# Inverse sums expanded on ScalarE, sigmoid through tanh, and one mask matmul for steps of two parts

### What does this kernel compute?

```python
r = sigmoid(xr @ W_r.T); k = xk @ W_k.T
ffn = r * (square(relu(k)) @ W_v.T)          # xr, xk: x mixed with the token before it

a1 = attn(q, k1, v1, causal=True)            # q, k: 96 wide, v: 32 wide, 16 heads
a2 = attn(q, ks, vs, causal=False)           # keys and values of 32 chosen tokens
a3 = attn(q, kw, vw, causal=True)
out = (g[:, 0] * a1 + g[:, 1] * a2 + g[:, 2] * a3) @ w_proj     # g: softmax gate, one per batch

x = x + 0.5 * ffn(layernorm(x)); x = x + attention(layernorm(x)); x = x + 0.5 * ffn(layernorm(x))
```

### Which lines change?

There are three parts. The expansion of the inverse sums with the gate moves from VectorE to ScalarE, as an activation Copy with a per-partition scale. VectorE keeps the reciprocal, which for two of the three uses is issued one slot earlier; ScalarE expands at slots 2, 9 and 14. The sigmoid of both feed-forward places becomes a tanh of half the argument; VectorE adds one in the product, and the factor 0.5 becomes 0.25. In a score step with two parts the two mask matmuls, one behind each part, become one of 256 columns behind both, written to the two last blocks through a strided view.

```diff
@@ score_step, TensorE
                 for a, h, qt, at, w in parts(n):
                     pe.matmul(o[:, at:at + w], qh[:, h * T + qt * 128:h * T + w], (k1h, kwh)[a][:, h * T:h * T + w],
-                              start=True, stop=False)
-                    m = pe.matmul(o[:, at + w - 128:at + w], ident_b[:], mask_b[:], start=False, stop=True)
+                              start=(at == 0), stop=False)
+                ends = [(at + w) // 128 - 1 for a, h, qt, at, w in parts(n)]
+                blocks = o[:].rearrange("p (k q) -> p k q", q=128)
+                if len(ends) == 2:
+                    m = pe.matmul(blocks[:, ends[0]:ends[1] + 1:ends[1] - ends[0], :], ident_b[:],
+                                  mask_b[:, None, :].broadcast_to([128, 2, 128]), start=False, stop=True)
+                else:
+                    m = pe.matmul(blocks[:, ends[0], :], ident_b[:], mask_b[:], start=False, stop=True)
                 m.then_inc(s_s, 1)
@@ make and ffn, ScalarE
-                    act.activation(m_sig[:], bank_of(now, "a_r")[:], ACT.Sigmoid).then_inc(M["sig"], 1)
+                    act.activation(m_sig[:], bank_of(now, "a_r")[:], ACT.Tanh, scale=0.5).then_inc(M["sig"], 1)
-                    act.activation(sig[p][:], bank[4 * p + 1][:], ACT.Sigmoid).then_inc(F["sig"], 1)
+                    act.activation(sig[p][:], bank[4 * p + 1][:], ACT.Tanh, scale=0.5).then_inc(F["sig"], 1)
@@ ScalarE
+            def factors(use, it):
+
+                g = (1, 0, 2)[use]
+                act.wait_ge(s_linv, 3 * it + use + 1)
+                act.activation(rexp[:].rearrange("p (j v) -> p j v", v=VH),
+                               linv[:, :, None].broadcast_to([128, NT * HG, VH]), ACT.Copy,
+                               scale=gb[:, g:g + 1]).then_inc(s_rexp, 1)
+
             def extras(now, n):
                 it = now.it
+                if n == 2 and not now.first:
+                    factors(2, it - 1)
+                if n == 9:
+                    act.wait_ge(s_gb, now.batch + 1)
+                    factors(0, it)
+                if n == 14:
+                    factors(1, it)
@@ make and ffn, VectorE (the same in both places)
-                    dve.tensor_tensor(m_sig[:], bank_of(now, "a_v")[:], m_sig[:], ALU.mult).then_inc(M["gated"], 1)
+                    dve.scalar_tensor_tensor(out=m_sig[:], in0=m_sig[:], scalar=1.0, in1=bank_of(now, "a_v")[:],
+                                             op0=ALU.add, op1=ALU.mult).then_inc(M["gated"], 1)
                     dve.wait_ge(M["gated"], c + 1)
-                    dve.scalar_tensor_tensor(out=xb, in0=m_sig[:], scalar=0.5, in1=xb, op0=ALU.mult,
+                    dve.scalar_tensor_tensor(out=xb, in0=m_sig[:], scalar=0.25, in1=xb, op0=ALU.mult,
                                              op1=ALU.add).then_inc(M["x"], 1)
@@ VectorE
             def factors(use, branch, it):
                 l = lsum[:, branch * NT * HG:(branch + 1) * NT * HG]
                 dve.reciprocal(linv[:], l).then_inc(s_linv, 1)
-                dve.wait_ge(s_linv, 3 * it + use + 1)
-                g = (1, 0, 2)[use]
-                dve.tensor_scalar(rexp[:].rearrange("p (j v) -> p j v", v=VH),
-                                  linv[:, :, None].broadcast_to([128, NT * HG, VH]),
-                                  gb[:, g:g + 1], None, ALU.mult).then_inc(s_rexp, 1)
@@ extras, VectorE
-                if n == 2 and not now.first:
+                if n == 1 and not now.first:
                     dve.wait_ge(s_exp, it * NS)
                     factors(2, 1, it - 1)
...
-                if n == 14:
+                if n == 13:
                     dve.wait_ge(s_exp, it * NS + NS // 2)
                     factors(1, 0, it)
```

More of the change, by code:

```diff
@@ L915, in _ @@
                     move_step(now, n - EV_LAG)
+            factors(2, ITERS - 1)
             act.wait_ge(s_part, 3 * ITERS - 1)
@@ L1275, in extras @@
                     dve.wait_ge(s_l2, it + 1)
-                    dve.wait_ge(s_gb, now.batch + 1)
                     factors(0, 2, it)
@@ L1375, in ffn @@
                     dve.wait_ge(F["v"], b + 1)
-                    dve.tensor_tensor(gated[p][:], bank[4 * p + 3][:], sig[p][:], ALU.mult).then_inc(F["gated"], 1)
+                    dve.scalar_tensor_tensor(out=gated[p][:], in0=sig[p][:], scalar=1.0, in1=bank[4 * p + 3][:],
+                                             op0=ALU.add, op1=ALU.mult).then_inc(F["gated"], 1)
                 for p, b in pair:
@@ L1379, in ffn @@
                     xb = x_all[:, bass.ds(b * T, T)]
-                    dve.scalar_tensor_tensor(out=xb, in0=gated[p][:], scalar=0.5, in1=xb, op0=ALU.mult,
+                    dve.scalar_tensor_tensor(out=xb, in0=gated[p][:], scalar=0.25, in1=xb, op0=ALU.mult,
                                              op1=ALU.add).then_inc(F["x"], 1)
```

### What did one profiled run look like?

How to read it: one execution, slowest core, us unless ns; L and a number is a source line. 1 busy time by engine, 2 the same in 40 slices (tenths; PEclk the granted TensorE clock), 3 DMA queues, 4 the chain that set the end, 5 groups by cost and what they waited for, 6 DMA issues and landing times.

```text
span 1826.2 us, 34608 instructions
## 1 busy us (share of the span) xinstructions
PE 1672.9 (92%) x10784; PEld 1092.3 (60%) x10784; DVE 1313.1 (72%) x3041; ACT 1033.8 (57%) x3041; POOL 213.2 (12%) x231
## 2 busy tenths in 40 slices
PE   2699999999999999899999999999998999999975
PEld 2366665665656656566556666566665666666644
DVE  3477786777767787677867777677776678777767
ACT  2266555665546655465555655466555665565555
POOL 1111111011101111110101110110111011011101
PEclk8799999999999999899999999999999999999988
DMA  2322121222211122112222212112221211222101
GB/s 61 107 57 53 48 69 46 58 60 56 68 50 51 45 69 71 49 46 53 59 61 59 53 48 72 51 47 54 68 69 43 53 51 55 71 60 59 44 1 46
DMA packets 96999, 102.39 MB, mean 56 GB/s; under 512 B 37408, under 2 KB 55072, under 8 KB 96800
## 3 DMA queue, kind: packets, MB, share of 16 engines
q1 hardware_dynamic: 96800, 99.88, 20.8%
HBM read 27.95 MB, written 2.10 MB: 16 GB/s over the span
## 4 chain that ended last, share of the span: by engine, by line
PE 70%; DVE 17%; issue 8%; ACT 2%; SPq 2%; DMA 1%; POOL 0%; DVEq 0%; ACTq 0%; POOLq 0%
PE bank L587 25%; PE bank L602 11%; PE bank L509 8%; PE bank L613 8%; PE bank L505 4%; PE bank L499 4%; DVE negmax L1209 3%; PE bank L589 2%; DVE rexp L1232 2%; DVE probs_t L1223 2%; PE bank L623 1%; PE bank L687 1%; SPq L367 1%; PE bank L634 1%; DVE heads L1177 1%
## 5 line engine op out<-in xcount | busy, mean ns | idle before, releaser
L798 ACT ACTIVATE probs<-bank,negmax 128x256 f32<-128x256 f32 (+3 forms) x1024 | 534.2, 527 | 649.7 <-DVE negmax L1209 482.3
L587 PE MATMUL bank<-heads 96*128 96x128 f32 (+3 forms) x2048 | 720.5, 453 | 18.6 <-DMA heads<-k_out 10.1
L1209 DVE TENSOR_REDUCE negmax<-bank 128x1 f32<-128x128 f32 (+2 forms) x768 | 367.5, 507 | 294.6 <-PE bank L589 286.9
L587 PEld LDWEIGHTS bank<-heads 96*128 96x128 f32 x2048 | 329.0, 193 | 172.8 <-issue 137.4
L602 PE MATMUL bank<-ident,probs 128*128 128x128 f32 x2560 | 393.3, 277 | 12.9 <-ACT probs_t L813 12.5
L602 PEld LDWEIGHTS bank<-ident,probs 128*128 128x128 f32 x2560 | 275.2, 143 | 179.0 <-issue 117.1
L589 PE MATMUL bank<-mask_b,ident_b 128*128 128x128 bf16 x1024 | 227.7, 222 | 0.0
L942 POOL TENSOR_TENSOR heads<-heads 128x512 f32<-128x512 f32 x64 | 81.0, 1266 | 1089.6 <-DVE heads L1177 1089.6
L798 ACT ACTIVATION_READ_ACCUMULATOR probs<-bank,negmax 128x1 f32 x1024 | 204.0, 199 | 0.0
L1223 DVE COPY probs_t<-bank 128x128 f32<-128x128 f32 (+2 forms) x384 | 182.8, 504 | 2.8 <-PE bank L602 2.8
L589 PEld LDWEIGHTS bank<-mask_b,ident_b 128*128 128x128 bf16 x1024 | 100.7, 98 | 105.2 <-issue 64.7
(11 more groups left out here) (207 smaller groups left out, 1939.0 us busy)
## 6 DMA issues: line engine op xcount, KB each, us to landing
heads<-heads SPq DMA_DIRECT2D x768, 64.0 KB, 2.0
wcs_s<-in_wc SPq DMA_DIRECT2D x32, 256.0 KB, 2.9
wcw_s<-in_wc SPq DMA_DIRECT2D x32, 256.0 KB, 2.6
heads<-k_out SPq DMA_DIRECT2D x128, 64.0 KB, 2.0
ksh<-s_out SPq DMA_DIRECT2D x384, 4.0 KB, 1.8
wq_s<-in_wq SPq DMA_DIRECT2D x32, 144.0 KB, 2.4
heads<-m_ck SPq DMA_DIRECT2D x32, 128.0 KB, 2.1
x_all<-in_x SPq DMA_DIRECT2D x8, 256.0 KB, 4.1
```

The source lines that it names most:

```text
L587: pe.matmul(o[:, at:at + w], qh[:, h * T + qt * 128:h * T + w], (k1h, kwh)[a][:, h * T:h * T + w], start=True, stop=False)
L798: m = act.activation(probs[:, p + at:p + at + w], s_bank[S_BANK[n]][:, at:at + w], ACT.Exp, bias=negmax[:, r:r + 1], accum_out=lsum[:, i:i ...
L1209: m = dve.tensor_reduce(negmax[:, r:r + 1], src[:, at:at + w], axis=AX.X, op=ALU.max, negate=True)
```

### What were the times without the change?

| what | value |
|---|---|
| time, median of 3 runs | 1827.86 us (1826.24 to 1829.44) |
| the profiled execution | 1828.04 us, span 1826.2 us |
| TensorE busy | 1672.9 us (92%) |
| VectorE busy | 1313.1 us (72%) |
| ScalarE busy | 1033.8 us (57%) |
| GpSimd busy | 213.2 us (12%) |
| attention stretch, 60 to 1780 us: TensorE busy | 1624.86 of 1720 us, granted clock 0.98 |
| tail, 1780 to 1826 us: TensorE, VectorE, ScalarE busy | 27.18, 36.93, 26.10 us |
| chain that ended last, by engine | PE 70%, DVE 17%, issue 8%, ACT 2%, the rest 3% |
| expansion rexp on VectorE, line 1232 | 96 times, 74.5 us, mean 776 ns |
| mask matmul, line 589 | 1024 times, mean 222 ns; its weight loads 98 ns |
| ScalarE waiting for the maxima negmax | 482.3 us and 166.9 us |
| ScalarE's copies of a 128x512 bank | 587 to 607 ns |

### What was expected?

The prediction took TensorE to bound the attention loop, busy 1624.9 of 1720 us. Savings of 28 + 10 + 1 + 2 = 41 us, less 7 us returning as other waits, gave 1794 us, range 1779 to 1813.

### What happened to the run time?

The edit saved 3.9% of the run time.

| | before | after |
|---|---|---|
| time, median | 1827.05 us (1825.74 to 1829.44) | 1755.97 us (1755.6 to 1759.38) |
| ratio | | 0.9614 (0.9597 to 0.963) |
| span of the profiled execution | 1826.2 us | 1754.3 us |
| TensorE, VectorE, ScalarE busy | 1672.9, 1313.1, 1033.8 us | 1625.9, 1243.4, 1057.6 us |
| attention, from 60 us to 46 us before the end | 1720 us | 1648 us |

The change takes 71 us, far more than the 34 us forecast, and all of it in the attention stretch. The tail keeps its length (56 us from its first matmul to the end of the span in both traces). TensorE's busy time fell by 47 us, although it computes every product and streams every column that it did before.

The account below looks back on a forecast made before the run.

Parts of the forecast that it names:

- the mask term: Two-part score steps: masks keep their columns, so 384 merged steps save a few ns each, 2 us in all.
- The bound: Attention loop: TensorE busy 1624.9 of 1720 us, so only its 95 us idle and what it streams can be won.
- The expansion: Attention loop: on ScalarE, gated sums come about 1 us earlier, saving 28 of TensorE's 33.6 us wait for them.
- Tanh: Shares the exponential's table: 15 loop loads go, saving 10 of 12.5 us waits for ScalarE's moves, plus 1 us in the tail.
- What was to come back as other waits: Three score banks tie TensorE to maxima and exponentials, so 7 us of the saving was taken off.
- The rival, 1850 us: ScalarE's 96 expansions run ahead of needed exponentials, 0.6 us each delaying a bank, no wait saved; chance of slower 0.04.

### Why was the prediction wrong: the size of the mask term, and TensorE's clock?

The prediction was 1794 us, range 1779 to 1813; the change took the kernel from 1827.05 to 1755.97 us, 71 us. The main cause is the merged mask matmul, which the forecast had valued at 2 us: alone it takes 43 us (1784.48 us). Its own stream time is not what it saves; it takes away a loss of 0.055 us in each of 384 steps, most of a second stall behind the loop's jump (8.3 to 1.0 us), and 37.5 of 61.4 us at half clock. The expansion on ScalarE alone takes 32 us (1795.82 us), tanh alone nothing (1827.45 us). 43 and 32 make 75 us against 71 measured together.

- **The bound, "only its 95 us of idle time and what it streams can be won": right on the engine, wrong on what can be won.** TensorE sets the pace, and what took neither its time nor its waits gave nothing. But its busy time fell by 47 us, from 1672.9 to 1625.9 us, with every column still streamed. Time in which it is busy and slow stood in no term.
- **The masks keep their columns, so a merged step was to save a few ns, 2 us in all: wrong, the step that failed most.** I had read one distance only, from a mask matmul to the next matmul, 0.06 us. The next distance shows the loss: 256 score columns took 0.49 us behind a mask matmul and 0.43 us elsewhere. With two separate mask matmuls moved behind both parts, the step fell from 1.04 to 0.98 us as it does with the merged one, and the kernel took 16 us less. In the trace before, a score matmul behind a mask does not start late; the first of its two passes holds the next one up, 0.27 us instead of 0.22 us for 256 columns. Its fp32 weights take 0.19 us to load, and the load starts with the short mask matmul, 0.06 us ahead. That this is why was argued and not tried.
- **Left out: the stalls behind the loop's jump.** In each turn of the loop TensorE stands still for 1.3 to 2.2 us, runs a few matmuls, and before the change stood still again for up to 1.6 us. With the masks merged the second stall shrank from 8.3 us in six turns to 1.0 us; with two masks behind both parts it stayed at 7.4 us. So the order of the masks is not it. The merged mask lets TensorE execute 768 instructions less in the run, 96 in a turn; with waits that do no work put in, 384 instructions more, both stalls grew by 2.8 us together. The instruction queue's packets say how. In every turn of the kernels before and after and of all six experiments, one of 16 KB starts 2.6 to 3.2 us ahead of the first matmul behind the jump and one 0.4 to 1.1 us behind it, and where there is a second stall, it ends 2.9 to 3.6 us behind that matmul and 2.3 to 3.0 us behind the start of that second packet. Up to that stall TensorE had 6 matmul instructions with two masks, in either order, 12 with the merged mask, and 9 with the merged mask and the added waits. So the second stall is what is left of about 3 us after the instructions that TensorE has at hand, and the change doubled these. The profile does not say which engine a packet is for; that these are TensorE's is read from their times, and no run moved the jump's target by itself. The Trainium skill's page "Runtime: NRT & Kernel Launch", section "Instruction fetch mechanics", says that a taken branch out of the fetched window must load its target before it goes on; the packets and stalls at every turn agree.
- **Left out: the clock.** The mean granted clock of 0.98 hid dips to 0.50: in each turn 6.8 us that began between the jump's two stalls or with the second, and 3.4 us behind the longest wait for the sums, 61.4 us in all. At 1.2 GHz a 512-column score matmul took 1.86 us instead of 0.86 us. In the changed kernel 6.8 us are left. Where TensorE would have streamed throughout, half of the 54.6 us that went is won, so 27 us at most. The merged mask alone leaves 23.9 us, the expansion alone 34.1 us and only the second of the two stretches gone, tanh alone all 61.4 us. A wait has no fixed price in clock, however: the 1.77 us wait for the sums was followed by half clock in six of seven cases before and in two of seven with the merged mask alone; the wait of about 1.7 us for ScalarE's moves in none of seven before, in two after the change and in four with the merged mask alone. What decides between them is not shown, so part of what the merged mask gives back in clock may be luck. One whole turn shows stall and clock together: 8.38 us from the query projection behind the jump to the next two-part step became 4.48 us, 3.9 us less, and there are six such turns.
- **The expansion: the mechanism was right, the size not.** VectorE needed 1.52 us beside GpSimd, ScalarE needs 0.71 us beside it, and TensorE's wait fell from 33.6 to 15.6 us, by 18 us and not 28 us: ScalarE comes to the expansion only behind its exponentials, in one case 1.25 us after VectorE's reciprocal was done. But the part is worth 32 us by itself, 15.9 us of waits and, by half of the 27.3 us at half clock that went, about 14 us of clock.
- **Tanh: wrong.** 10 us of waits and 1 us of tail were to go with the table loads. With 24 of 25 loads gone and nothing else changed, the time stayed the same, so they cost nothing. The wait of TensorE for ScalarE's moves, 12.5 us before, was 13.1 us after the change and 12.5 us with tanh alone; in the trace before, one of them ends at 440.0 us, and VectorE had been at the sums of squares for the next batch until 437.9 us and took the maxima only then, far from any table load (381.4 and 383.3 us in that turn).
- **What was to come back as other waits, 7 us: wrong in sign.** Shorter waits gave more than themselves, through the clock.
- **The rival, 1850 us: did not come.** ScalarE's 96 expansions of 0.71 us fitted into its idle time.

The sum as the runs give it: 16 us from the place of the masks; 27 us from having one instead of two, of which the traces show 5.6 us less stall and 41 us less at half clock (20 us at most); 32 us from the expansion; 4 us less than their sum when all stand together. The parts of the 27 us were read from the traces, and not separated by a run of their own.

### What carries over to other kernels?

On an engine that is over 90% busy, price a removed matmul by the distance between the starts of all its neighbours with and without it, and not by its own stream time. Where TensorE is the bound, look first at which waits and stalls the half-clock stretches follow: in the turn shown, 3.9 us went with a 1.6 us stall. Do not count on it, as the same wait is followed by half clock in one kernel and not in another. Where a loop's turn shows two stalls, count what TensorE runs between them: instructions taken out elsewhere in its program can move the second. A table load or any other work on an engine with 40% idle time is worth nothing until a trace shows that someone waits for it.

### What did the runs show of the hardware?

A fp32 score matmul of 256 columns takes 0.05 us longer behind a bf16 mask matmul (0.49 against 0.43 us to the start of the next matmul); transposes behind a mask lose nothing. Two bf16 mask matmuls in a row cost about as much as one of twice the columns, 0.12 against 0.11 us. A loop's jump costs TensorE 1.3 to 2.2 us, and a second stall ends 2.9 to 3.6 us behind the first matmul after it, beside a packet of 16 KB on the instruction queue. A wait of 1.7 to 1.8 us in an otherwise busy stretch was followed by half clock in some cases and not in others, in the same trace. VectorE's expansion took 0.49 us by itself and up to 1.54 us beside GpSimd, ScalarE's 0.71 to 0.74 us always.
